# Eight-core conditioned transformer pair: projection tiles reordered, head outputs split out of PSUM, value products issued for two key tiles together

## Chip, cores and metric

One Trainium2 chip, all 8 cores, one launch. Each core has TensorE (PE), VectorE (DVE), ScalarE (ACT), GpSimd (POOL), SyncE (SP, here the issuer of nearly all DMAs) and 16 DMA engines; PEld is PE's weight load. The metric is the device time of the slowest core in microseconds, median of several runs.

## What is computed

Two transformer layers on x of shape (2, 2048, 512). A core works for one batch and owns 512 of its 2048 rows. It computes layer 0 for all 2048 rows (window attention over 128 rows, then a feed-forward part), then keys and values of layer 1 for all rows, and queries, attention and output for its own 512.

```python
# layer 0 (all 2048 rows): x2 = ff(window_attention(x)), with its residuals
# layer 1 (x2 is `hidden`; 16 heads of 32 columns)
h = _sln(hidden, w, ln_g, ln_b, Wg, bg, Wb, bb)
qkv = (h @ Wqkv.T + bqkv).reshape(B, N, num_heads, hd, 3)
q, k, v = (jnp.moveaxis(qkv[..., i], 2, 1) for i in range(3))
energy = jnp.einsum('bhqd,bhkd->bhqk', q, k)
att = jax.nn.softmax(energy, axis=-1) / D ** 0.5
out = jnp.moveaxis(jnp.einsum('bhqk,bhkd->bhqd', att, v), 1, 2).reshape(B, N, D)
h1 = out @ Wp.T + bp + hidden
return _sln(h1, w, ln_g, ln_b, Wg, bg, Wb, bb) + h1
```

## The kernel before

It is written engine by engine: each phase has a function per engine, and semaphores written by hand order them. Nothing is reordered by a scheduler. The phases are `window_attention`, `feed_forward`, `project_qkv`, `full_attention` and `output`. Products that need precision are made as three matmuls of rounded halves (`triple`, L72 to L74), with "hi" and "lo" parts.

`project_qkv` (L1195) makes 36 tiles of 128x512, listed in `TILES`: q of the own rows (4 tiles, by head group g), then k and v of four blocks b of 512 rows. A tile is 12 matmuls on PE. ACT evacuates it into `fh` (L1343), DVE makes the rest `fl` (L1402), and SP stores both. For head groups 0 and 1 they go by three DMAs within SBUF into the stacked operands `qst` and `kst`, counted by `early.back[g]`; for groups 2 and 3 to DRAM (`q_hl`, `k_hl`). `fh` and `fl` have a slot per g, so a k tile waits in `slot_free` until the DMAs of the last tile of that g have landed. Beside the tiles run the layer norm of the next rows (DVE statistics, POOL, PE transposes `turn`, ACT `affine`) at the steps in `STATS`, `NORM`, `TURN` and `LOAD`.

A softmax needs its row maxima ahead of the exponentials. `Lookahead` ("looks") makes them: one matmul of keys and queries (L1116) and one DVE maximum (L1135) each, three PSUM banks, 256 looks and 4 turns in all. 128 stand between the projection's matmuls (`LOOKS`), the rest in the attention.

`full_attention` (L1468) walks over 4 items (groups of 4 heads) and 16 key tiles each. For a key tile PE makes 4 scores (L1635, three PSUM banks), ACT 4 exponentials into `prob` (L1571, a ring of 4 key tiles), and PE, one key tile later, `values` (L1656): 4 products of 32 columns side by side, 8 instructions. The exponentials' sums over keys come in three ways: `PE_SUMS` by the same kind of product (L1640), `POOL_SUMS` added by POOL (L1549) and `DVE_SUMS` (last item) by DVE (L1608), with `add_sums` folding the accumulators in. After an item, ACT copies its values out of PSUM into `o` (L1557), DVE inverts the sums (L1581, two halves), multiplies (L1585), and `split_o` (L1594, L1596) makes the two halves for the output product at the key tiles in `SPLIT_O`. An exponential waits until `values` and POOL are done with the ring slot of four key tiles ago.

`output` (L1702) loads the own rows of x2 and the bias b_p in the last item, POOL adds them (L1764), PE adds them into the output product (L1857), and 12 pieces of the output product (9 of head groups 0 to 2, 3 additions of x2) stand between the last item's scores.

## Time and profile before

| | us |
|---|---|
| median of 3 runs (1050.97 to 1052.74) | 1052.37 |
| the profiled execution | 1051.16 |
| its span (slowest core, core 1; others 1044.3 to 1049.0) | 1049.4 |
| projection with looks, from 669.5 | 149.5 |
| attention, items 0 to 2, to 977.6 | 158.6 |
| last item, to the last sum at 1031.3 | 53.7 |
| output's tail | 18.1 |

The spans are between first and last instruction of a core; the profiled execution has 1.8 us around the span. A stage of the table ends where the next one's first PE instruction of that kind starts. Busy PE time counts a pipelined matmul in full (390 ns), while the next may start after 230 ns, so the starts tell the pace and the busy share does not.

### The profile page before, as it was taken

Reading aid. Unit: us, or ns where it says so; the run is one execution under the profiler, and the core shown is the slowest. Engines: PE = TensorE matmul, PEld = TensorE weight load, DVE = VectorE, ACT = ScalarE, POOL = GpSimd, SP = SyncE. Lnnn points to the kernel's source line nnn. Section 1 sums busy time; section 2 is a strip of 40 time slices with the busy share of each in tenths; the row PEclk is TensorE's granted clock in tenths of the full one; section 3 lists DMA queues with packets and bytes.
Section 4 is the critical chain, followed back from the end, with each engine's and each line's share of the span. In section 5 each row is a group of like instructions: output and inputs, shape, how many; then the busy total and the mean of one; then the engine's idle time right before and its main releaser. Section 6 shows DMA issues by size and latency. Waiting matters only on the chain.

```text
span 1049.4 us, 13357 instructions; the slowest of 8 cores (1044.3 to 1049.4 us)
## 1 busy us (share of the span) xinstructions
PE 987.9 (94%) x5037; PEld 720.3 (69%) x5037; DVE 652.2 (62%) x940; ACT 425.3 (41%) x1003; POOL 313.4 (30%) x213
## 2 busy tenths in 40 slices
PE   2899999999999999999999999969999999999997
PEld 2677777877877887887888788848788544444343
DVE  4787878788754543334233446338889756566994
ACT  2444444545643411221221123224521565666763
POOL 2011110121201132022011202212300597888781
PEclk9999999999999999999999999989999999999998
DMA  8803111411127301101100230393597207010101
GB/s 258 254 12 135 34 58 41 134 62 61 51 82 209 113 10 51 61 11 44 58 11 11 91 131 1 99 179 84 104 150 163 43 1 151 2 41 2 61 1 41
DMA packets 42954, 81.35 MB, mean 78 GB/s; under 512 B 4202, under 2 KB 4670, under 8 KB 42691
## 3 DMA queue, kind: packets, MB, share of 16 engines
q1 hardware_dynamic: 40484, 75.86, 26.8%
q10 hardware_dynamic: 2406, 4.63, 2.0%
q8 instruction: 40, 0.66, 0.3%
q14 instruction: 24, 0.20, 0.1%
HBM read 57.79 MB, written 14.75 MB: 69 GB/s over the span
## 4 chain that ended last, share of the span: by engine, by line
PE 76%; DVE 12%; DMA 5%; issue 3%; ACT 3%; SPq 1%; POOL 0%; DVEq 0%; ACTq 0%; POOLq 0%
PE psum L72 17%; PE psum L74 17%; PE psum L73 17%; PE psum L1116 6%; PE psum L1656 5%; PE psum L1635 5%; PE psum L1640 2%; DMA win_wqkv_raw<-in_w_qkv 2%; PE psum L711 1%; DMA all_qst<-qkv_fh 1%; PE psum L697 1%; PE psum L745 1%; DMA all_kst<-qkv_fl 1%; DVE all_mx L1135 1%; ACT l_prob L1571 1%
## 5 line engine op out<-in xcount | busy, mean ns | idle before, releaser
L1135 DVE TENSOR_REDUCE all_mx<-psum 128x1 f32<-128x512 f32 x256 | 163.4, 683 | 65.0 <-PE psum L1116 64.5
L1571 ACT ACTIVATE l_prob<-psum 128x512 f32<-128x512 f32 x256 | 133.4, 602 | 77.4 <-PE psum L1635 73.1
L912 ACT ACTIVATE ff_g<-psum,l_cols 128x512 f32<-128x512 f32 x64 | 44.0, 689 | 247.2 <-PE psum L74 247.2
L1549 POOL TENSOR_TENSOR l_acc<-l_acc,l_prob 128x2048 f32<-128x2048 f32 x30 | 139.0, 4634 | 17.0 <-ACT l_prob L1571 14.7
L948 DVE CAST ff_gh<-ff_g 128x512 fp32r<-128x512 f32 x64 | 34.8, 544 | 173.3 <-ACT ff_g L912 170.8
L72 PE MATMUL psum<-win_wqkv_hi,win_hl 128*128 128x512 f32 x192 | 81.1, 423 | 3.3 <-DVE win_hl L559 1.9
L72 PE MATMUL psum<-l_rows_hi,l_w_lo 128*128 128x512 f32 x208 | 83.5, 401 | 0.5 <-DVE l_w_lo L144 0.5
L73 PE MATMUL psum<-l_rows_lo,l_w_hi 128*128 128x512 f32 x208 | 81.8, 393 | 0.0
L74 PE MATMUL psum<-l_rows_hi,l_w_hi 128*128 128x512 f32 x208 | 81.8, 393 | 0.0
L1116 PE MATMUL psum<-all_kst,all_qst 96*128 96x512 f32 x192 | 76.7, 412 | 2.6 <-DMA all_kst<-qkv_fl 1.5
L74 PE MATMUL psum<-win_wqkv_hi,win_hh 128*128 128x512 f32 x192 | 77.7, 405 | 0.0
L73 PE MATMUL psum<-win_wqkv_lo,win_hh 128*128 128x512 f32 x192 | 77.6, 404 | 0.0
L72 PE MATMUL psum<-ff_w_hi,ff_gl 128*128 128x512 f32 x192 | 75.7, 394 | 0.0
L74 PE MATMUL psum<-ff_w_hi,ff_gh 128*128 128x512 f32 x192 | 74.9, 390 | 0.0
L73 PE MATMUL psum<-ff_w_lo,ff_gh 128*128 128x512 f32 x192 | 74.7, 389 | 0.0
L348 POOL TENSOR_TENSOR win_var<-win_ss,all_eps 128x1 f32<-128x1 f32 x20 | 7.1, 357 | 220.5 <-ACT win_sq L381 220.5
L1635 PE MATMUL psum<-all_qst,all_kst 98*128 98x512 f32 x192 | 70.8, 418 | 2.0 <-ACT l_prob L1571 1.9
L1656 PE MATMUL psum<-l_prob,l_v 128*32 128x512 f32 x512 | 68.4, 606 | 1.9 <-ACT l_o L1557 1.7
L424 ACT ACTIVATE win_pr<-psum,win_negmax 128x128 f32<-128x128 f32 x128 | 45.0, 378 | 56.7 <-DVE win_negmax L585 56.7
L1116 PEld LDWEIGHTS psum<-all_kst,all_qst 96*128 96x128 f32 x192 | 36.1, 188 | 30.2 <-DVE all_mx L1135 12.5
L1635 PEld LDWEIGHTS psum<-all_qst,all_kst 98*128 98x128 f32 x192 | 35.1, 188 | 28.4 <-ACT l_prob L1571 20.0
L904 POOL TENSOR_TENSOR ff_xo<-ff_xo,ff_xres 128x512 f32<-128x512 f32 x16 | 20.7, 1325 | 100.2 <-DVE ff_xo L999 100.2
(228 smaller groups left out, 2137.0 us busy)
## 6 DMA issues: line engine op xcount, KB each, us to landing
ff_w_raw<-in_w_ff SPq DMA_DIRECT2D x5, 1024.0 KB, 17.9
win_xres<-in_x SPq DMA_DIRECT2D x16, 256.0 KB, 2.9
x<-win_xo SPq DMA_DIRECT2D x16, 256.0 KB, 2.0
ff_xw<-x SPq DMA_DIRECT2D x16, 256.0 KB, 2.6
ff_xres<-x SPq DMA_DIRECT2D x16, 256.0 KB, 4.7
x<-ff_xo SPq DMA_DIRECT2D x16, 256.0 KB, 2.0
all_kst<-qkv_fh SPq DMA_DIRECT2D x16, 256.0 KB, 6.3
win_xw<-in_x SPq DMA_DIRECT2D x14, 256.0 KB, 3.1
```

The source lines that it names most:

```text
L72: pe.matmul(out, lhs[1], rhs[0], start=start, stop=False)
L73: pe.matmul(out, lhs[0], rhs[1], start=False, stop=False)
L74: return pe.matmul(out, lhs[0], rhs[0], start=False, stop=stop)
L424: e = act.activation(pr[:, h], score(h), ACT.Exp, bias=negmax[:, 4 * (h % 2) + h // 2:4 * (h % 2) + h // 2 + 1], accum_out=sums[:, h:h + 1])
L912: act.activation(g[:, c_ % 2], ps_f[c_ % 2], ACT.Gelu_apprx_tanh, bias=cols[:, COL["b_ff1"] + c_:COL["b_ff1"] + c_ + 1]).then_inc(gelu_don ...
L948: dve.tensor_copy(gh[:, p], g[:, p]).then_inc(gh_done, 1)
L1116: pe.matmul(self.bank(at), qst[0:96, h, t * P:(t + 1) * P], kst[0:96, h, block * D:(block + 1) * D], start=True, stop=True).then_inc(self. ...
L1135: dve.tensor_reduce(self.mx[:, p, col:col + 1], self.bank(at), AX.X, ALU.max).then_inc(self.done, 1)
L1549: pool.tensor_tensor(a, first, prob[:, kt % RING], ALU.add).then_inc(pool_done, 1)
L1571: act.activation(prob[:, kt % RING, h], ps_st[:, count(item, U, HG * kt + h) % BANKS, :], ACT.Exp).then_inc(exp_done, 1)
L1635: pe.matmul(ps_st[:, n % BANKS, :], kst[item % 3][:, h, kt * P:(kt + 1) * P], qst[item % 3][:, h, :], start=True, stop=True).then_inc(scor ...
L1656: mm = pe.matmul(ps_o[HD * h:HD * h + HD, :], v[kt // 8][:, item, kt % 8, HD * h:HD * h + HD], prob[:, kt % RING, h, :], start=kt == 0, st ...
```

## The change

Three parts, all behind the feed-forward phase.

1. `project_qkv`: the tiles of head groups 2 and 3 of q and of the first k block are moved behind those of groups 0 and 1, with the first v block between. `fh` and `fl` become a ring of six slots (`F_RING`). SP no longer waits for the last x2 stores ahead of its first q store, and the two DMAs of ones come after tile 8. The layer norm's first steps are one later, looks begin at tile 9 instead of 8, and at the end 10 tiles have six looks instead of 8. The own rows are loaded here too, POOL adds b_p, and SP stores them to a new tensor `x2b`, from which `output` loads.
2. `full_attention`: PE issues the values of two key tiles, and the sums that fall to it, in one run, at every even key tile (`add_pair`). Looks are shared out by `PER_TILE`, with one instead of three at key tiles 2 to 4 of items 1 and 2. In the last item DVE adds one pair instead of seven tiles, POOL 9 tiles instead of 5, PE 5 instead of 4.
3. The scaled output is written back into PSUM, and `split_o` reads it there, at key tile 4 of every next item. `o` is one buffer, and the next item's first sum waits for the split instead of for the multiplication.

The diff, cut to its core (in PE's loop the removed lines stand between the added ones):

```diff
-        RING = 4
-        at = early.work_at
-        fh = m.at("fh", [P, RING, D], F32R, at)
-        fl = m.at("fl", [P, RING, D], F32R, at + 4 * D * 4)
-        xw = m.at("xw", [P, RING, D], F32, at + 8 * D * 4)
-        xn = m.at("xn", [P, 2, D], F32, at + 12 * D * 4)
-        hf = m.at("hf", [P, 2, C, P], F32, early.qst_at[2])
+        RING, F_RING = 4, 6
+        at, row = early.work_at, D * 4
+        fh = m.at("fh", [P, F_RING, D], F32R, at)
+        fl = m.at("fl", [P, F_RING, D], F32R, at + F_RING * row)
+        xw = m.at("xw", [P, RING, D], F32, at + 2 * F_RING * row)
+        xn = m.at("xn", [P, 2, D], F32, early.qst_at[2])
+        hf = m.at("hf", [P, 2, C, P], F32, early.qst_at[2] + 2 * row)
+        bp = m.at("bp", [P, D], F32, early.gap_at + 256)
...
-        GROUPS = [("q", 0), ("k", 0), ("v", 0), ("k", 1), ("v", 1), ("k", 2), ("k", 3), ("v", 2), ("v", 3)]
-        TILES = [(kind, b, n) for kind, b in GROUPS for n in range(C)]
+        bp_loaded, own_done, own_stored = s("bp_loaded"), s("own_done"), s("own_stored")
+        GROUPS = [("q", 0, (0, 1)), ("k", 0, (0, 1)), ("q", 0, (2, 3)), ("v", 0, range(C)), ("k", 0, (2, 3))] + [
+            (kind, b, range(C)) for kind, b in (("k", 1), ("v", 1), ("k", 2), ("k", 3), ("v", 2), ("v", 3))]
+        TILES = [(kind, b, n) for kind, b, part in GROUPS for n in part]
...
-        STATS = {step: t for t, step in enumerate([0, 2, 4, 6, 9, 11, 13, 15, 16, 17, 18, 19])}
+        STATS = {step: t for t, step in enumerate([1, 3, 5, 7, 9, 11, 13, 15, 16, 17, 18, 19])}
...
-        LOAD = {NORM_AT[t - RING] + 1: t for t in range(RING, LN_TILES)}
+        OWN = range(LN_TILES, LN_TILES + K)
+        LOAD = {NORM_AT[t - RING] + 1: t for t in range(RING, LN_TILES + K)}
+        BIAS = {step + 3: t for step, t in LOAD.items() if t in OWN}
+        STORE = {step + 5: t for step, t in LOAD.items() if t in OWN}
...
-        LOOKS = [0] * 8 + [4] * 20 + [6] * 8
+        LOOKS = [0] * 9 + [4] * 17 + [6] * 10
...
-            kind, b, g = TILES[i]
-            if kind == "q":
+            if F_AT[i] < F_RING:
                 return
+            kind, b, g = F_TILES[F_AT[i] - F_RING]
             if g < 2:
-                eng.wait_ge(early.back[g], 48 * (b + 1))
+                eng.wait_ge(early.back[g], 48 * (b + 2))
             else:
-                eng.wait_ge(f_stored[g - 2], 32 * (b + 1))
+                eng.wait_ge(f_stored[g - 2], 32 * (b + 2))
...
-            for sem, count in before.more["stored"]:
-                sp.wait_ge(sem, count)
-            for g in range(2):
-                sp.dma_start(kst[g][3 * HD:3 * HD + 2].bitcast(F32).rearrange("o h t -> o (h t)"), ones_d).then_inc(early.ones_back[0], 16)
             for i in range(len(TILES)):
+                if i == 1:
+                    sp.wait_ge(*before.more["added"])
                 if i in LOAD:
+                    if LOAD[i] == 2 * K:
+                        for sem, count in before.more["stored"]:
+                            sp.wait_ge(sem, count)
                     load(sp, LOAD[i])
                 store(i)
+                if i in STORE:
+                    t = STORE[i]
+                    wait(sp, own_done, t - LN_TILES + 1)
+                    sp.dma_start(x2b[(t - LN_TILES) * P:(t - LN_TILES + 1) * P, :], xw[:, t % RING]).then_inc(own_stored, 16)
+                if i == 2 * C:
+                    for g in range(2):
+                        sp.dma_start(kst[g][3 * HD:3 * HD + 2].bitcast(F32).rearrange("o h t -> o (h t)"), ones_d).then_inc(early.ones_back[0], 16)
...
+                if i in BIAS:
+                    t = BIAS[i]
+                    if t == LN_TILES:
+                        pool.wait_ge(bp_loaded, 16)
+                    pool.wait_ge(x_loaded[t % RING], 16 * (t // RING + 1))
+                    pool.tensor_tensor(xw[:, t % RING], xw[:, t % RING], bp[:], ALU.add).then_inc(own_done, 1)
...
-    FIRST_LOOK, LOOKS = before.more["looked"], 3
-    LOOK_AT = [min(FIRST_LOOK + LOOKS * n, len(looks.slots)) for n in range(KT * ITEMS + 1)]
-    assert LOOK_AT[KT * END - 3] == len(looks.slots)
-    PE_SUMS = [(4, 6, 9, 12, 15)] * END + [(11, 13, 14, 15)]
-    DVE_SUMS = [()] * END + [(2, 3, 5, 7, 8, 10, 12)]
+    PER_TILE = ([3, 3, 3, 4] * 4 + [3, 3, 1, 1, 1] + [3] * 11 + [3, 3, 1, 1, 1] + [3, 4, 3, 4, 4, 4, 3, 3, 1])
+    LOOK_AT = [before.more["looked"]]
+    for n in range(KT * ITEMS):
+        LOOK_AT.append(LOOK_AT[n] + (PER_TILE[n] if n < len(PER_TILE) else 0))
+    assert LOOK_AT[-1] == len(looks.slots)
+    PE_SUMS = [(4, 6, 9, 12, 15)] * END + [(6, 9, 12, 14, 15)]
+    DVE_SUMS = [()] * END + [(2, 3)]
     POOL_SUMS = [[k for k in range(KT) if k not in PE_SUMS[i] + DVE_SUMS[i]] for i in range(ITEMS)]
     POOL_AT = [sum(len(k) - 1 for k in POOL_SUMS[:i]) for i in range(ITEMS + 1)]
-    POOL_END = KT - 2
+    DVE_PAIR = 10
...
-    SPLIT_O = {(END - 1, 12): 0, (END - 1, 13): 1, (END, 5): 2}
...
-                act.activation(o[item], ps_o, ACT.Copy).then_inc(o_copied, 1)
+                wait(act, on_done, item)
+                act.activation(o[:], ps_o, ACT.Copy).then_inc(o_copied, 1)
...
-                    if kt == 0 and h == 3 and item > 0:
+                    if kt == 0 and h == 1 and item > 0:
...
-                    dve.tensor_tensor(o[item], o[item], ps_sum, ALU.mult).then_inc(on_done, 1)
+                    dve.tensor_tensor(ps_sum, o[:], ps_sum, ALU.mult).then_inc(o_scaled, 1)
             def split_o(g):
-                wait(dve, score_mm, 2 * U)
-                wait(dve, on_done, g + 1)
                 if g == 0:
                     dve.wait_ge(*before.more["bias"])
-                dve.tensor_scalar(oh[:, g], o[g], bvs[:, g:g + 1], None, ALU.add).then_inc(o_split, 1)
-                wait(dve, o_split, 2 * g + 1)
-                dve.scalar_tensor_tensor(ol[:, g], o[g], bvs[:, g:g + 1], oh[:, g].bitcast(F32), ALU.add, ALU.subtract).then_inc(o_split, 1)
+                if g == 1:
+                    wait(dve, score_mm, 2 * U)
+                wait(dve, o_scaled, g + 1)
+                dve.tensor_scalar(oh[g], ps_sum, bvs[:, g:g + 1], None, ALU.add).then_inc(oh_done, 1)
+                wait(dve, oh_done, g + 1)
+                dve.scalar_tensor_tensor(ol[g], ps_sum, bvs[:, g:g + 1], oh[g].bitcast(F32), ALU.add, ALU.subtract).then_inc(on_done, 1)
...
-                if kt in (2, 3, 4) and item > 0:
+                if kt in (2, 3) and item > 0:
                     finish(item - 1, kt - 2)
-                if (item, kt) in SPLIT_O:
-                    split_o(SPLIT_O[item, kt])
+                if kt == 3 and item > 0:
+                    finish(item - 1, 2)
+                if kt == 4 and item > 0:
+                    split_o(item - 1)
...
+            def add_pair(item, kt):
+                if kt == 2 and item > 0:
+                    finish(item - 1)
+                if item == END and kt == DVE_PAIR:
+                    wait(pe, dve_done, DVE_OPS)
+                    add_sums(acc[:, (END + 1) % 2], False, False)
+                old, first = (item, kt - 2) if kt > 0 else (item - 1, KT - 2)
+                if old >= 0:
+                    for old_kt in (first, first + 1):
+                        if old_kt in PE_SUMS[old]:
+                            sums(old, old_kt)
+                    for old_kt in (first, first + 1):
+                        values(old, old_kt)
             for n, (item, kt) in enumerate(tiles):
                 a, b = LOOK_AT[n], LOOK_AT[n + 1]
-                cut = [min(a + k, b) for k in range(LOOKS)] + [b]
-                old, old_kt = (item, kt - 1) if kt > 0 else (item - 1, KT - 1)
+                cut = [min(a + k, b) for k in range(3)] + [b]
                 score(item, kt, 0)
                 if item == END:
                     beside(pe, kt)
                 looks.tensor(pe, cut[0], cut[1])
                 score(item, kt, 1)
-                if n > 0 and old_kt in PE_SUMS[old]:
-                    sums(old, old_kt)
-                if item == END and kt == POOL_END:
+                if kt % 2 == 0:
+                    add_pair(item, kt)
+                if (item, kt) == (END, KT - 1):
+                    sums(END, KT - 2)
                     wait(pe, pool_done, POOL_AT[ITEMS])
                     add_sums(acc[:, END % 2], False, False)
-                if item == END and kt == KT - 1:
-                    wait(pe, dve_done, DVE_OPS)
-                    add_sums(acc[:, (END + 1) % 2], False, False)
-                if kt == 2 and item > 0:
-                    finish(item - 1)
-                if n > 0:
-                    values(old, old_kt)
+                    values(END, KT - 2)
...
-                sp.dma_start(xres[:, t], x2[t * P:(t + 1) * P, :]).then_inc(xres_loaded[t], 16)
+                sp.dma_start(xres[:, t], x2b[t * P:(t + 1) * P, :]).then_inc(xres_loaded[t], 16)
...
-                wait(pe, xres_done, t + 1)
+                pe.wait_ge(xres_loaded[t], 16)
```

SP at the start of the projection. `x2<-ff_xo` are the last stores of the phase ahead, `qst` and `kst` the stacked queries and keys of head groups 0 and 1. Before:

```order
L842 DMA ff_xw<-x2 128x512 [waits ff_stored1,ff_xn_done]
...
L851 DMA x2<-ff_xo 128x512 [waits ff_x2_done] x4
L1296 DMA all_kst0_49<-ones_d 2x8192 [waits ff_stored1,ff_stored0]
L1296 DMA all_kst1_50<-ones_d 2x8192
L1284 DMA all_qst0_51<-qkv_fh_86 32x4x512 [waits qkv_fl_done]
...
L1267 DMA qkv_xw_88<-x2 128x512 [waits qkv_xn_done]
L1291 DMA q_hl<-qkv_fh_86 128x512 [waits qkv_fl_done]
L1291 DMA q_hl<-qkv_fl_87 128x512
...
L1287 DMA all_kst0_49<-qkv_fh_86 32x4x512 [waits qkv_fl_done]
```

And now:

```order
L851 DMA x2<-ff_xo 128x512 [waits ff_x2_done] x4
L1299 DMA all_qst0_51<-qkv_fh_86 32x4x512 [waits qkv_fl_done]
...
L1299 DMA all_qst1_52<-qkv_fh_86 32x4x512 [waits qkv_fl_done,ff_x2_done]
...
L1302 DMA all_kst0_49<-qkv_fh_86 32x4x512 [waits qkv_fl_done]
...
L1302 DMA all_kst1_50<-qkv_fh_86 32x4x512 [waits qkv_fl_done]
...
L1306 DMA q_hl<-qkv_fh_86 128x512 [waits qkv_fl_done]
```

The first stacked keys are stored right behind the first queries, no longer behind the DRAM stores of q, and the wait for the x2 stores (`ff_stored`) is gone from this place.

PE in the attention's item 0, two key tiles. L1116 (L1117 now) are looks, L1635 (L1671) scores, L1656 (L1692) values, L1640 (L1676) sums. Before:

```order
L1656 MATMUL psum<-l_prob,l_v_73 32x512 x4
L1116 MATMUL psum<-l_kst_75,all_qst_53 128x512
L1635 MATMUL psum<-all_qst_51,all_kst_49 128x512
L1116 MATMUL psum<-l_kst_75,all_qst_53 128x512
L1635 MATMUL psum<-all_qst_51,all_kst_49 128x512 x2
L1116 MATMUL psum<-l_kst_75,all_qst_53 128x512
L1635 MATMUL psum<-all_qst_51,all_kst_49 128x512
L1640 MATMUL psum<-l_prob,all_scale 32x512 x4
L1656 MATMUL psum<-l_prob,l_v_73 32x512 x4
```

And now:

```order
L1692 MATMUL psum<-l_prob,l_v_73 32x512 x8
L1117 MATMUL psum<-l_kst_75,all_qst_53 128x512
L1671 MATMUL psum<-all_qst_51,all_kst_49 128x512
L1117 MATMUL psum<-l_kst_75,all_qst_53 128x512
L1671 MATMUL psum<-all_qst_51,all_kst_49 128x512 x2
L1117 MATMUL psum<-l_kst_75,all_qst_53 128x512
L1671 MATMUL psum<-all_qst_51,all_kst_49 128x512
L1117 MATMUL psum<-l_kst_75,all_qst_53 128x512
L1671 MATMUL psum<-all_qst_51,all_kst_49 128x512
...
L1676 MATMUL psum<-l_prob,all_scale 32x512 x4
L1692 MATMUL psum<-l_prob,l_v_73 32x512 x8
```

The 32-column products stood after every 7 others; they now stand in runs twice as long, after every 14.

DVE around the last item, from the loading of the output weights on. Before:

```order
L1619 CAST l_wp_hi<-l_wp_raw 128x2048
L144 TENSOR_TENSOR l_wp_lo<-l_wp_raw,l_wp_hi 128x2048
L1581 RECIPROCAL psum<-psum 128x256 x2
L1608 TENSOR_TENSOR l_acc<-l_prob 128x2048
L1585 TENSOR_TENSOR l_o_99<-l_o_99,psum 128x512
L1594 TENSOR_SCALAR l_o_hi<-l_o_99,all_bvs 128x512
L1596 SCALAR_TENSOR_TENSOR l_o_lo<-l_o_99,all_bvs,l_o_hi 128x512
L1608 TENSOR_TENSOR l_acc<-l_acc,l_prob 128x2048 x5
```

And now:

```order
L1655 CAST l_wp_hi<-l_wp_raw 128x2048
L144 TENSOR_TENSOR l_wp_lo<-l_wp_raw,l_wp_hi 128x2048
L1615 RECIPROCAL psum<-psum 128x256 x2
L1619 TENSOR_TENSOR psum<-l_o,psum 128x512
L1642 TENSOR_TENSOR l_acc<-l_prob 128x2048
L1628 TENSOR_SCALAR l_o_hi_107<-psum,all_bvs 128x512
L1630 SCALAR_TENSOR_TENSOR l_o_lo_111<-psum,all_bvs,l_o_hi_107 128x512
```

Five of DVE's six adds of 128x2048 are gone, and the split reads PSUM.

## Rows read from the trace of the kernel before

**Rows 1.** Windows, core 1: us, busy (instructions) of PE, PEld, DVE, ACT, POOL; clock; DMA.
```profile
669.50:819.00 149.50, 138.49 (x610) 111.53 (x609) 110.73 (x189) 49.47 (x98) 29.08 (x42) 0.97 0.70 137
...
693.00:700.00 7.00, 1.66 (x6) 1.57 (x7) 2.98 (x6) 4.27 (x10) 1.96 (x3) 0.50 1.07 267
...
977.60:1031.30 53.70, 50.46 (x284) 21.01 (x284) 42.99 (x13) 33.88 (x65) 36.12 (x10) 1.00 0.10 30
```
**Rows 2.** PE's waits, 660 to 1050 us: total us, times, longest.
```profile
PE psum L1456 <- DVE qkv_xn L1394: 8.6, 1, 8.6
...
PE psum L1640 <- DVE l_o L1585: 2.3, 2, 1.1
PE psum L1656 <- ACT l_o L1557: 1.7, 3, 0.6
PE psum L1116 <- DMA all_kst<-qkv_fl: 1.5, 1, 1.5
...
PE psum L1109 <- DVE all_m L1141: 0.9, 1, 0.9
```
**Rows 3.** The chain that ended last, in the projection: start, us, what.
```profile
679.76 12.93 DMA all_qst<-qkv_fh
```
**Rows 4.** SP's timeline (issue times): the first q store and the last x2 stores.
```profile
671.89 4.07 SPq L851 DMA_DIRECT2D x<-ff_xo  x4
...
678.39 0.71 SPq L1284 DMA_DIRECT2D all_qst<-qkv_fh  x1
```
**Rows 5.** PE's timeline in the projection: start, us, line, operands; idle before in brackets.
```profile
669.53 0.39 PE L72 MATMUL psum<-l_rows_hi,l_w_lo 128*128 128x512 f32 x1
...
672.25 0.39 PE L72 MATMUL psum<-l_rows_hi,l_w_lo 128*128 128x512 f32 x1
...
698.34 1.11 PE L1456 MATMUL psum<-all_ident,qkv_xn 128*128 128x128 f32 x4 [8.64 <-DVE qkv_xn L1394]
...
702.53 0.40 PE L74 MATMUL psum<-l_rows_hi,l_w_hi 128*128 128x512 f32 x1
```
**Rows 6.** PE's timeline in item 0, four key tiles.
```profile
843.53 1.06 PE L1656 MATMUL psum<-l_prob,l_v 128*32 128x512 f32 x8
844.53 0.50 PE L1116 MATMUL psum<-l_kst,all_qst 96*128 96x512 f32 x1
844.87 0.39 PE L1635 MATMUL psum<-all_qst,all_kst 98*128 98x512 f32 x1
...
846.03 0.41 PE L1635 MATMUL psum<-all_qst,all_kst 98*128 98x512 f32 x1
846.44 1.06 PE L1656 MATMUL psum<-l_prob,l_v 128*32 128x512 f32 x8
...
849.35 1.07 PE L1640 MATMUL psum<-l_prob,all_scale 128*32 128x512 f32 x8
...
851.20 0.50 PE L1116 MATMUL psum<-l_kst,all_qst 96*128 96x512 f32 x1
```
**Rows 7.** ACT's timeline, the exponentials of one key tile.
```profile
845.30 2.07 ACT L1571 ACTIVATE l_prob<-psum 128x512 f32<-128x512 f32 x4 [0.84 <-PE psum L1635]
```
**Rows 8.** PE's timeline at key tile 5 of item 1, a sum.
```profile
886.91 1.94 PE L1640 MATMUL psum<-l_prob,all_scale 128*32 128x512 f32 x8 [1.13 <-DVE l_o L1585]
```
**Rows 9.** POOL's timeline: two adds of item 0, one of the last item.
```profile
843.56 9.32 POOL L1549 TENSOR_TENSOR l_acc<-l_acc,l_prob 128x2048 f32<-128x2048 f32 x2 [0.30 <-ACT l_prob L1571]
...
1008.81 5.47 POOL L1549 TENSOR_TENSOR l_acc<-l_acc,l_prob 128x2048 f32<-128x2048 f32 x1 [1.14 <-ACT l_prob L1571]
```
**Rows 10.** DVE's timeline in the last item.
```profile
993.51 4.73 DVE L1594 TENSOR_SCALAR l_o_hi<-l_o,all_bvs 128x512 fp32r<-128x512 f32 x1
999.86 23.14 DVE L1608 TENSOR_TENSOR l_acc<-l_acc,l_prob 128x2048 f32<-128x2048 f32 x5
```
**Rows 11.** PE's timeline: the last item's first and last run of 32-column products.
```profile
977.61 1.06 PE L1640 MATMUL psum<-l_prob,all_scale 128*32 128x512 f32 x8
...
1031.27 1.06 PE L1640 MATMUL psum<-l_prob,all_scale 128*32 128x512 f32 x8 [0.94 <-ACT l_prob L1571]
```

More of the change, by code:

```diff
@@ L1374, in scalar @@
                     act.wait_ge(hl_done, LN_TILES)
+                    act.wait_ge(own_stored, 16 * K)
+                    for sem, count in before.more["stored"]:
+                        act.wait_ge(sem, count)
                     early.load_qk(act, 2, q_hl, k_hl)
@@ L1390, in normalise @@
                 p = t % 2
+                if t == 0:
+                    for sem, count in before.more["stored"]:
+                        dve.wait_ge(sem, count)
                 wait(dve, mv_done, t + 1)
@@ L1753, in sync @@
             sp.wait_ge(out_stored, 16 * N)
[L1755 to L1764 removed]
         def gpsimd(pool):
[L1767 to L1768 removed]
+            pool.wait_ge(*before.more["scores"])
             pool.memset(ones[:], 1.0).then_inc(ones_set, 1)
@@ L1939, in _ @@
         def _(pool):
-            for phase in (win, ff, qkv):
+            for phase in (win, ff, qkv, att, last):
                 phase.gpsimd(pool)
-            att.gpsimd(pool, beside=last.more["first"]["gpsimd"])
-            last.gpsimd(pool)
         @block.scalar
```

86 lines of the change are left out of this document (40 added, 46 removed).

## The prediction, made before the change was timed

> **What bounds the kernel now.** I read the windows by stage first. The projection has PE busy 138.5 of 149.5 us at a mean clock of 0.97, with DMA at 0.70; the last item has 50.5 of 53.7 [rows 1]. Busy time counts overlapped matmuls in full, so I then read PE's waits and its timeline. One wait stands out: 8.6 us at a transpose of the projection [rows 2], PE idle until 698.34 [rows 5]. The chain of waits leads back from it to one DMA, the third of the first q tile's stacked stores, issued at 679.76 and 12.93 us on its way [rows 3]. The first k tile wants that tile's slot of `fh`; ACT stands still at it, DVE behind ACT, PE behind DVE. Afterwards the granted clock is 0.50 (the lower of the two levels, 1.2 GHz) between 693 and 700 [rows 1].
>
> In the attention PE is paced by its own instruction stream. A key tile with three looks starts its values at 843.53 and the next at 846.44, 2.91 us [rows 6]. Between lie seven 512-column matmuls of full width and one run of 32-column products. Full-width starts are 0.23 to 0.235 us apart there (five from 844.87 to 846.03), so 7 are 1.645 and the run costs 1.265. With a sum in it the run reaches from 849.35 to 851.20, 1.85, against 1.00 from 843.53 to 844.53 [rows 6]: a second group of products in a run costs 0.85. So a group costs 0.85 and every run another 0.41, before, behind and in the slower first matmul after it. That 0.41 is what pairing can save.
>
> **Part 1, projection.** Gone: the idle 8.6 us; the slow clock behind it, where a transpose group and 9 matmuls take 698.34 to 702.53 = 4.2 us [rows 5] against 0.45 + 9 x 0.227 = 2.5 at full clock, so 1.7; and the wait of the first look for stacked keys, 1.5 [rows 2]. Together 11.8. The pace behind the 0.227 is 12 matmuls in 672.25 - 669.53 = 2.72 us [rows 5].
>
> What is late next: with six slots, the first store whose landing anyone needs is that of k group 0, wanted by the first look in tile 9. PE is there at 669.5 + 9 x 2.72 + 3 x 0.45 + 0.7 = 696.1. The stacked stores can now start as soon as the x2 stores are issued, 671.89 + 4.07 = 676.0, and not at 678.4 [rows 4]. In the trace the third of six stacked stores landed at 692.7, 14.3 us after 678.4; I take it that all six were then through, 2.4 us each. Nine in order from 676.0 end at 697.5, a wait of 1.4. If the ninth took no longer than that 12.93 from its issue at about 681.5, there is none; if all twelve end together, at 704.6, it is 8.5. I take 2, since the order of issue is the likelier. Two more tiles with six looks, where PE needs 4.2 us and DVE six maxima and a rest, may cost 0.3. Part 1: 11.8 - 2 - 0.3 = **9.5 us gained**, bounds 3 and 11.8.
>
> At nothing I cost three edits. The own rows' four loads and four stores (2 MB) find 0.30 of the DMA engines' 149.5 us free [rows 1]; without that cover they would hold up the key loads for item 2, which ACT issues after waiting for them, and behind ACT the last v tiles, with three banks (12 us) of slack. POOL's four adds of 128x512 find it busy 29 of 149.5 us [rows 1]. DVE waits for the x2 stores ahead of its first normalisation, at most until about 678; queued behind are the `fl` of tile 2 and then PE's tile 5, 4 us later.
>
> **Part 2, items 0 to 2**, from the first score at 819.0 to 977.61 [rows 11], 158.6 us. The runs of 32-column products in this stretch were 15 + 16 + 16 = 47; now they stand at even key tiles only, 7 + 8 + 8 = 23. 24 x 0.41 = 9.9.
>
> Stalls that go: 2.3 us for DVE's multiplication ahead of the next item's first sum and 1.1 (two of the three waits for ACT's copy of `o`) [rows 2]. The sum now comes at key tile 6. DVE has until then 3.4 us of reciprocals, the multiplication, two split steps of some 0.7 and 5 looks instead of 9: about 9 us from the end of sums, and PE comes after some 11. The copy has two key tiles instead of one. Also the slow clock behind the first of these stalls (the products take 1.94 instead of 1.06 [rows 8], about 1.5 over the run), and 0.9 at the turn [rows 2]. Together 5.8. I add 1.5 for the tail of item 2, where ACT limits four key tiles without looks, now two.
>
> New waits: between two runs PE issues 14 full-width matmuls, 0.28 + 14 x 0.235 = 3.6 us, and ACT needs six exponentials at 0.52 (four are 2.07 [rows 7]) behind the first score: 845.30 - 844.53 = 0.77 to its start, so 4.0 to the end of the last. Most runs begin with products that don't need the last one, and hide the 0.4. Sums of key tiles 9 and 15 come first and do need it: 6 x 0.4 = 2.4 lost. In the key tiles with one look ACT limits too, 0.4 more.
>
> POOL: ten adds an item at 4.66 (9.32 for two [rows 9]) and some 0.05 between are 47.1, and the first waits for key tile 1. By the above an item takes PE 46 to 48. So POOL is as late as PE from here on; I take 0.5 lost. Part 2: 9.9 + 5.8 + 1.5 - 2.4 - 0.4 - 0.5 = **14 us gained**, bounds 4 (no gain from pairing) and 16.
>
> **Part 3, last item**, 977.61 to 1031.27 = 53.7 us [rows 11]. DVE's seven-tile sum goes. Five of its six adds took 23.14, and 4.73 of its time went to a split step [rows 10]; ACT waited 4 us for it. I walk through the pairs with the same numbers. The fold of item 2's POOL sum waits for POOL to 5.9 after the start (its tenth add), 1 us late. Then run and gap alternate: 8.6, 11.5, 13.4, 16.9, 18.8, 22.4, 25.1, 28.6, 32.2 (four groups at key tile 10), 35.8, 37.6, 42.3 (two additions of x2), 45.0. The sum of key tile 14 ends at 48.4. POOL's eighth add starts after the exponentials of key tile 13, at 43.3, its predecessor's end, and ends at 48.0, just in time. Fold, values, two scores and their exponentials, then the last sum at 52.0: **1.7 gained**. The bounds are -4 and +3.
>
> Here a rule bears on POOL's pace. The trace has its adds at 4.66 beside DVE's maxima and at 5.47 beside DVE's adds [rows 9], and DVE's split step of 128x512 took 4.73, a whole POOL add [rows 10]; I take 4.66, as DVE has one add left. The Trainium skill, "SBUF — State Buffer", section "Who interferes with whom", says that a DVE instruction with two SBUF inputs, or in a two-port mode, shares a lock with GpSimd, and one with at most one SBUF input does not. By that rule the new split, which reads PSUM, never meets POOL, and 4.66 stands. By the slower row eight adds would be 6.5 us longer.
>
> **The sum.** 9.5 + 14 + 1.7 = 25.2. The profiled execution took 1051.16 (1.2 under the median), so 1026.0 on its scale and **1027** on the median's. The output's tail of 18.1 us is untouched.
>
> **Rivals.**
> *The stacked stores are late.* All twelve end together, the first look waits 8.5 instead of 2, and the clock drops behind it as it did before: 6.5 + 1.7 = 8 more, 1035. For it: the third store took 12.93 us with only three stacked ones behind it [rows 3], so DMAs issued later do take part of its time. Against: here the k tile's stores are awaited five tiles after their issue, not two.
> *Pairing saves nothing.* If the 0.41 belongs to a key tile and not to a run, or ACT's chain fills it, part 2 and 3 lose 9.9 and 2: 1039. Against it: the run with a sum in it costs only 0.85 more [rows 6].
> *POOL becomes the bound.* At 4.85 an add instead of 4.66, 38 adds are 7 us longer and ACT's ring waits with them: 1034.
> *Slower.* The same mechanism at the pace beside DVE's adds. With 38 adds in the path, the gain of 25 is used up at 4.66 + 25 / 38 = 5.3 us an add; at 5.47 with gaps the kernel ends at 1027 + 38 x 0.81 = 1058. It would need DVE's split and maxima to slow POOL as two-input adds do. Its adds at 4.66 beside maxima speak against it.
> *It does not do what it says*: stalls move on, and the total stays within 0.2% (about what a measurement can tell from no change).
>
> **Chances.** Forecast (1021 to 1033) 0.60; late stores 0.12; POOL bound 0.13; no gain from pairing 0.08; unchanged 0.03; slower 0.04. Faster by over 0.2%: 0.93; within: 0.03; slower: 0.04. The range reaches from a full gain with no new waits (11.8 + 16 + 3 = 31, so near 1020) to the third rival's 1039: 1019 to 1039.
>
> **What would show it.** Right: no wait of several us at an L1456 transpose and no granted clock of 0.50 in the projection, which lasts 140 us; pairs of key tiles 5.3 to 5.5 us long without a sum; items of 46 to 48 us; POOL nearly without idle time in items 0 to 2. Wrong: a wait of the first look above 5 us; runs of 32-column products that end with 0.4 us per key tile as before; waits of ACT for POOL above 1 us each; in the last item, PE waiting for POOL's last add by more than 1 us.

## The result, and the profile after

The changed kernel takes 1042.34 us (median of 4 runs, 1041.71 to 1042.46), the kernel before 1052.28 beside it: a ratio of 0.9906 (95% interval 0.9889 to 0.9923), 9.9 us faster. The forecast was 1027, with a range from 1019 to 1039: the sign is right, the size is less than half.

The stage table comes from TensorE's timeline of each core: the projection runs from its first matmul to the first score, the attention from there to the end of its last values. The page of before was core 1's, that of after is core 0's. In some runs below half of the cores show a lower granted clock, so "at full clock" marks the median of the runs in which every core's mean was at least 0.98, and where it is not said all runs count.

| | before, core 1 | before, median of 8 | after, core 0 | after, median of 8 |
|---|---|---|---|---|
| projection | 149.4 | 149.3 | 150.8 | 146.6 |
| attention | 214.2 | 212.7 | 206.6 | 206.6 |

So the projection gave 2.7 us by the medians where 9.5 were forecast, the attention 6.1 where 14 + 1.7 were.

TensorE's longest waits after the change; columns: total, times, longest, in us. The 8.6 us at the transpose [rows 2] are gone. In their place stands a wait of looks for DVE's maxima. The first look's wait for stacked keys is 0.6.

```profile
PE psum L1117 <- DVE all_mx L1136: 7.2, 3, 5.8
PE psum L72 <- ACT l_v L1368: 1.7, 1, 1.7
...
PE psum L1671 <- ACT l_prob L1605: 1.0, 4, 0.3
...
PE psum L1117 <- DMA all_kst<-qkv_fl: 0.6, 1, 0.6
```

TensorE's timeline around the first looks, which answers to [rows 5]:

```profile
693.76 0.50 PE L1117 MATMUL psum<-all_kst,all_qst 96*128 96x512 f32 x1 [0.63 <-DMA all_kst<-qkv_fl]
...
702.64 0.79 PE L1117 MATMUL psum<-all_kst,all_qst 96*128 96x512 f32 x1 [5.80 <-DVE all_mx L1136]
703.23 1.05 PE L1490 MATMUL psum<-all_ident,qkv_xn 128*128 128x128 f32 x4
```

Three looks fit into their banks, the fourth waits 5.8 us, on every core (5.79 to 5.82). DVE and GpSimd in the same stretch:

```profile
701.44 0.55 DVE L1427 TENSOR_SCALAR qkv_xn<-qkv_xw,qkv_mv,qkv_rstd 128x512 f32<-128x512 f32 x1 [11.68 <-POOL qkv_rstd L1335]
701.90 0.68 DVE L1136 TENSOR_REDUCE all_mx<-psum 128x1 f32<-128x512 f32 x1
```

```profile
687.75 0.56 POOL L1335 TENSOR_TENSOR qkv_rstd<-qkv_var,all_half 128x1 f32<-128x1 f32 x1
699.25 0.10 POOL L1360 MEMSET qkv_cleared_mark<- 128x1 f32 x1 [10.95 <-issue]
...
700.80 0.55 POOL L1335 TENSOR_TENSOR qkv_rstd<-qkv_var,all_half 128x1 f32<-128x1 f32 x1
```

Read backwards: the fourth look waits for the first one's maximum, which stands behind a normalisation on DVE, which wants GpSimd's `rstd`, and GpSimd has done nothing for 10.95 us. At step 5 it waits for six stacked stores (`early.back[0]`, now 96 where it was 48) and then clears the semaphores of the first block. The chain that ended last shows the same: one DMA, then GpSimd's queue (POOLq, L1359 is the clearing) until the memset of L1360 at 699.25.

```profile
678.19 15.53 DMA all_kst<-qkv_fl
...
693.80 0.05 POOLq L1359
```

So GpSimd waited until 693.7 and then cleared for some 5.4 us. Behind the stall the clock is at its lower level: the windows show a granted clock of 0.51 over 6.4 us, with 17 matmuls.

```profile
693.00:702.60 9.60, 3.21 (x13) 2.19 (x12) 1.16 (x3) 0.69 (x2) 2.01 (x4) 0.97 1.06 240
702.60:709.00 6.40, 6.36 (x17) 5.11 (x18) 3.92 (x7) 2.13 (x5) 1.97 (x3) 0.51 0.39 99
```

In the attention, one pair of item 1, which answers to [rows 6]:

```profile
896.58 1.06 PE L1676 MATMUL psum<-l_prob,all_scale 128*32 128x512 f32 x8
897.46 1.90 PE L1692 MATMUL psum<-l_prob,l_v 128*32 128x512 f32 x16
899.29 0.50 PE L1117 MATMUL psum<-all_kst,all_qst 96*128 96x512 f32 x1
899.63 0.40 PE L1671 MATMUL psum<-all_qst,all_kst 98*128 98x512 f32 x1
...
901.78 0.91 PE L1671 MATMUL psum<-all_qst,all_kst 98*128 98x512 f32 x2
902.53 0.39 PE L1117 MATMUL psum<-all_kst,all_qst 96*128 96x512 f32 x1
902.76 0.42 PE L1671 MATMUL psum<-all_qst,all_kst 98*128 98x512 f32 x1
903.11 1.48 PE L1692 MATMUL psum<-l_prob,l_v 128*32 128x512 f32 x9
```

The run lasts from 896.58 to 899.29, 2.71; the gap from there to 903.11 is 3.82. Its 14 full-width matmuls would take 3.5 (0.34 behind the run, 12 x 0.235, 0.33 ahead of the next). The difference is in the two scores at 901.78, which take 0.75 to the next start and not 0.47. ScalarE's exponentials in that gap start 0.44 behind the first score and follow each other without a break:

```profile
900.07 4.03 ACT L1605 ACTIVATE l_prob<-psum 128x512 f32<-128x512 f32 x8 [2.56 <-PE psum L1671]
```

There are eight scores in a gap and three banks for them, so the last score waits for the fifth exponential: 899.63 + 0.44 + 5 x 0.504 = 902.59, and it starts at 902.76. As TensorE's own idle time this is nearly nowhere to be seen (1.0 us above). The weight loads of the scores wait for exponentials 114 times in the attention:

```profile
PEld psum L1671 <- ACT l_prob L1605: 30.7, 114, 0.8
```

By itself that row proves little: in the kernel before it was 26.2 us in 64 waits. With exponentials of half the width (`half_exp` below) it falls to 7.2 us in 23 waits.

A pair without a sum takes 5.67 us, two single key tiles took 2 x 2.91 = 5.82: 0.15 saved, not 0.41.

### The profile page after: what moved, and what is told of

Read it like the earlier page. It is cut to its first block, busy times and chain, and to the rows that moved or that the text cites. A ratio compares the mean times of both kernels' runs of the same rounds, so it can differ in the third digit from the quotient of the medians.

```text
span 1040.7 us, 13392 instructions; the slowest of 8 cores (1033.8 to 1040.7 us)
## 1 busy us (share of the span) xinstructions
PE 986.7 (95%) x5045; PEld 721.8 (69%) x5045; DVE 617.5 (59%) x935; ACT 422.9 (41%) x1003; POOL 325.6 (31%) x217
## 4 chain that ended last, share of the span: by engine, by line
PE 76%; DVE 10%; DMA 4%; issue 3%; POOL 2%; ACT 2%; ACTq 1%; SPq 1%; POOLq 0%; DVEq 0%
PE psum L72 18%; PE psum L74 17%; PE psum L73 17%; PE psum L1671 6%; PE psum L1117 5%; PE psum L1692 5%; PE psum L1676 2%; POOL l_acc L1584 2%; DMA win_wqkv_raw<-in_w_qkv 2%; PE psum L711 2%; DMA all_kst<-qkv_fl 1%; ACTq L1192 1%; PE psum L745 1%; PE psum L697 1%; DMA qkv_xw<-x 1%
## 5 line engine op out<-in xcount | busy, mean ns | idle before, releaser
L1584 POOL TENSOR_TENSOR l_acc<-l_acc,l_prob 128x2048 f32<-128x2048 f32 x34 | 158.4, 4658 | 15.7 <-ACT l_prob L1605 11.6
L1605 ACT ACTIVATE l_prob<-psum 128x512 f32<-128x512 f32 x256 | 130.7, 618 | 66.1 <-PE psum L1671 64.8
L1117 PE MATMUL psum<-all_kst,all_qst 96*128 96x512 f32 x192 | 76.2, 416 | 7.9 <-DVE all_mx L1136 7.2
L1671 PE MATMUL psum<-all_qst,all_kst 98*128 98x512 f32 x192 | 75.4, 433 | 0.7 <-ACT l_prob L1605 0.5
L1692 PE MATMUL psum<-l_prob,l_v 128*32 128x512 f32 x512 | 61.2, 594 | 0.0
L1671 PEld LDWEIGHTS psum<-all_qst,all_kst 98*128 98x128 f32 x192 | 35.2, 188 | 34.9 <-ACT l_prob L1605 22.7
L1117 PEld LDWEIGHTS psum<-all_kst,all_qst 96*128 96x128 f32 x192 | 37.0, 193 | 25.7 <-DVE all_mx L1136 10.0
```

What stands on the lines that cost most here:

```text
L1117: pe.matmul(self.bank(at), qst[0:96, h, t * P:(t + 1) * P], kst[0:96, h, block * D:(block + 1) * D], start=True, stop=True).then_inc(self. ...
L1584: pool.tensor_tensor(a, first, prob[:, kt % RING], ALU.add).then_inc(pool_done, 1)
L1605: act.activation(prob[:, kt % RING, h], ps_st[:, count(item, U, HG * kt + h) % BANKS, :], ACT.Exp).then_inc(exp_done, 1)
L1671: pe.matmul(ps_st[:, n % BANKS, :], kst[item % 3][:, h, kt * P:(kt + 1) * P], qst[item % 3][:, h, :], start=True, stop=True).then_inc(scor ...
L1692: mm = pe.matmul(ps_o[HD * h:HD * h + HD, :], v[kt // 8][:, item, kt % 8, HD * h:HD * h + HD], prob[:, kt % RING, h, :], start=kt == 0, st ...
```

## Experiments

The experiments ran in four groups, on three chips; at full clock the kernel before took 1051.2, 1050.9, 1051.6 and 1053.0 us beside them, and the changed kernel was not timed again. So small differences are read from the traces. Stage times are medians over the cores; an item's time is from the run at its key tile 2 to the next item's.

**`clear_late`: GpSimd's clearing out of the way.**

```
-                if i == 5:
+                if i == 22:
                     pool.wait_ge(fl_done, 1)
-                    pool.wait_ge(early.back[0], 96)
+                    pool.wait_ge(early.back[0], 144)
                     for sem in ended:
```

> The changed kernel, with GpSimd's clearing of the ended semaphores (and its wait for stacked stores ahead of it) moved from step 5 to step 22 of the projection. Theory (the missed step is what is queued behind this wait): GpSimd no longer holds back rstd, DVE's normalisation and the looks' maxima; TensorE's idle 5.8 us at 702.6 and the half clock behind it (some 1.7) go, the projection takes 140 us instead of 147 (median of the cores), the time is 1035 us (1033 to 1037). Rival (something else, stacked stores or DVE's own load, is as late at that place): the stall stays within 2 us of its size, the time is 1041.

Measured: 1032.5 us, ratio 0.9827 (0.9814 to 0.9841). The projection takes 138.6 instead of 146.6, 8.0 less; the 5.8 us are gone, TensorE waits 0.9 in all for maxima, and the clock stays up:

```profile
693.00:702.60 9.60, 9.46 (x43) 7.40 (x42) 7.42 (x13) 3.42 (x7) 1.99 (x3) 1.00 1.08 221
702.60:709.00 6.40, 6.40 (x32) 5.17 (x31) 5.75 (x10) 3.50 (x7) 1.95 (x3) 1.00 0.71 233
```

So what stands at one step of an engine that is busy a fifth of this stage cost 8.0 of the 10.7 us that the change could gain there.

**`wait_only`: is it the wait or the clearing?**

```
                 if i == 5:
                     pool.wait_ge(fl_done, 1)
                     pool.wait_ge(early.back[0], 96)
+                if i == 22:
+                    pool.wait_ge(early.back[0], 144)
                     for sem in ended:
```

> The changed kernel, with GpSimd's wait for the stacked stores of k tile 0 still at step 5 of the projection, but the clearing of the semaphores behind it moved to step 22. It tells the wait (6.0 us of the 10.95 in which GpSimd did nothing for others) from the clearing (4.9). Theory (the sum of the two is too long for three look banks, the wait alone isn't): DVE's normalisation comes at 696.5 instead of 701.4, TensorE waits under 1 us for a look's bank, the projection takes 139.5 us (138.5 to 141) instead of 147. Rival (the wait alone does it): a stall above 3 us stays, 144.

Measured (one run): 1033.4 us, projection 138.5. GpSimd still waits there:

```profile
693.57 1.29 POOL L1341 TENSOR_TENSOR l_rows_lo<-qkv_hf,l_rows_hi 128x512 fp32r<-128x512 f32 x1 [5.58 <-DMA all_kst<-qkv_fl]
```

but is through in time for the looks. Of the 10.95 us the wait alone costs nothing, and the longest wait of a look for a maximum is 0.9. It takes the clearing behind it to run past what three banks can hold. The clearing alone, with the old count of 48, was not tried. In the changed kernel's trace all six stacked stores of q had landed by 687.7 (the last issued at 676.2, 11.5 us on its way), ahead of GpSimd's arrival at this wait at 688.3, so the old count would have held nothing up. An estimate from these rows: the clearing would have ended near 693.7, about where `wait_only` goes on, at no cost.

**`before_late20`: did the clearing cost as much before?** The kernel before, clearing at step 20 (and waiting for 144).

> The kernel before, with the clearing moved from step 5 to step 20 of its projection. Theory (there the clearing falls behind the slot that the stacked q stores hold, and adds its own part to the late normalisation of tile 3): a gain of 0 to 3 us, the 8.6 us at the transpose stay; 1050.5. Rival (the clearing was a cost of its own there too, as large as in the changed kernel): 8 us or more.

Measured: ratio 1.0003 (0.9989 to 1.0016). The clearing cost nothing in the kernel before: TensorE stood still for the slot of `fh` anyway (9.0 us at the transpose in this run), and no look was waiting. It became dear in the changed kernel, where that stall is gone; by the estimate above the raised count has its part in it.

**`no_pairs`: the values one key tile at a time.**

```
-                old, first = (item, kt - 2) if kt > 0 else (item - 1, KT - 2)
+                old, old_kt = (item, kt - 1) if kt > 0 else (item - 1, KT - 1)
...
-                if kt % 2 == 0:
-                    add_pair(item, kt)
+                add_pair(item, kt)
```

> The changed kernel, with the values issued one key tile at a time again (at every key tile, as before), all else as changed. Theory (in the gap between two runs ScalarE's chain of exponentials on three score banks is the limit, so a pair saves 0.15 us with looks beside it and loses 0.2 in the last item): 18 pairs x 0.15 - 7 x 0.2 = 1.3 us slower than the changed kernel, 1044 (1042 to 1046). Rival (the prediction's 0.41 us per run of 32-column products): 24 x 0.41 + 2 = 12 us slower, 1054.

Measured: 1041.2 us at full clock (4 of 12 runs, 1040.9 to 1042.8), and on the cores at full clock 208.1 us of attention against the changed kernel's 206.6. The rival's 12 us are out by far. The pairs are worth 1.5 us of attention, and in the time no difference from the changed kernel's 1042.3 can be told. The single run and its gap stand as before, 1.00 and 1.91:

```profile
891.16 1.07 PE L1692 MATMUL psum<-l_prob,l_v 128*32 128x512 f32 x8
892.16 0.50 PE L1117 MATMUL psum<-all_kst,all_qst 96*128 96x512 f32 x1
...
894.07 1.06 PE L1676 MATMUL psum<-l_prob,all_scale 128*32 128x512 f32 x8
```

**`half_exp`: exponentials of half the width.** It leaves out half of them, but for the first four key tiles.

```
+                    part = D if item == 0 and kt < RING else D // 2
-                    act.activation(prob[:, kt % RING, h], ps_st[...], ACT.Exp)
+                    act.activation(prob[:, kt % RING, h, 0:part], ps_st[..., 0:part], ACT.Exp)
```

> The changed kernel, with every exponential of the attention over 256 of its 512 columns, but for the first four key tiles of item 0; what stands in the other half is left from those. Theory (exponentials limit the gap between runs): pairs with six looks fall from 5.67 to 5.35 us, the gap to 0.34 + 12 x 0.235 + 0.33 = 3.5; in the last item a gap falls from 4.0 to 3.6. Rival (DVE's maxima, or the order of the instructions alone): 5.67 stays in the stretches with looks.

Measured (one run, 1032.5 us): 5.32 us for a pair with six looks, item 1 takes 47.0 instead of 50.1. The gap is the 3.47 of the matmuls alone:

```profile
895.56 1.92 PE L1693 MATMUL psum<-l_prob,l_v 128*32 128x512 f32 x16
897.41 0.50 PE L1117 MATMUL psum<-all_kst,all_qst 96*128 96x512 f32 x1
...
900.88 1.06 PE L1677 MATMUL psum<-l_prob,all_scale 128*32 128x512 f32 x8
```

With this ScalarE's chain is shown to fill the gaps with six looks. Those with seven stay at 3.84, above their 3.73: something else is there. In the last item, where the output product's matmuls stand in the place of looks, the gap falls from 4.02 to 3.73, so there the chain is the limit too.

**`score_first`: the chain started one matmul earlier.**

```
-                looks.tensor(pe, cut[1], cut[2])
-                score(item, kt, 2)
+                if kt % 2 == 0:
+                    score(item, kt, 2)
+                    looks.tensor(pe, cut[1], cut[2])
+                else:
+                    looks.tensor(pe, cut[1], cut[2])
+                    score(item, kt, 2)
```

> The changed kernel, with the first score behind a paired run ahead of the look that stood before it: ScalarE can start its chain one matmul (0.235 us) earlier, DVE one later. Theory (exponentials limit): pairs with six looks take 5.45 instead of 5.67 us, those with seven hardly less, 20 pairs give 2 to 4 us: 1039. Rival (DVE's maxima on three look banks limit): pairs get 0.1 to 0.2 longer, 1045. If neither limits: 1042.

Measured: 1042.1 at full clock (6 of 13 runs): the expected 1039 failed, and so did the rival's 1045. In the trace the rival holds for one kind of gap: those with seven looks grow from 3.85 to 4.09, those with six stay (3.79 after 3.81), and the attention is 2.3 us longer (208.9). ScalarE did start 0.54 instead of 0.78 us behind the run, but two looks now stood between the first score and the second, and the second exponential came late: eight took 4.24 (897.09, core 2) instead of 4.03. Hence the next run.

**`look_after`: both scores ahead of their looks.**

```
+                if kt % 2 == 0:
+                    score(item, kt, 2)
+                    looks.tensor(pe, cut[1], cut[2])
+                    score(item, kt, 3)
+                    looks.tensor(pe, cut[2], cut[3])
...
```

> The changed kernel, with both scores behind a paired run one place earlier, each with its look or looks behind it (score, look, score, look, and not look, score, look, score; in score_first two looks stood between these scores, and the second exponential came 0.2 us late). Theory (from a run's end to the next run, five exponentials of 0.52 us and their start bound the gap): in pairs with six looks the gap is 3.58 instead of 3.82 us, some 14 such pairs give 2.8 us: 1039.5 (1038.5 to 1041). Rival (the looks' own order or DVE's maxima bound it): 1042, gaps of 3.8 stay.

Measured: 1040.1 at full clock (7 of 11 runs, 1038.5 to 1042.1), attention 205.4. With six looks a pair takes 5.43, as expected:

```profile
898.84 1.92 PE L1692 MATMUL psum<-l_prob,l_v 128*32 128x512 f32 x16
900.70 0.50 PE L1671 MATMUL psum<-all_qst,all_kst 98*128 98x512 f32 x1
901.04 0.40 PE L1117 MATMUL psum<-all_kst,all_qst 96*128 96x512 f32 x1
...
904.27 1.06 PE L1676 MATMUL psum<-l_prob,all_scale 128*32 128x512 f32 x8
```

Item 1 gets 1.3 shorter (48.8), but gaps with seven looks grow from 3.85 to 4.09, and take part of it back. There a look waits (822.28, two in 0.84 us):

```profile
822.28 1.00 PE L1117 MATMUL psum<-l_kst,all_qst 96*128 96x512 f32 x2
823.12 0.64 PE L1671 MATMUL psum<-all_qst,all_kst 98*128 98x512 f32 x2
...
824.15 1.06 PE L1692 MATMUL psum<-l_prob,l_v 128*32 128x512 f32 x8
```

**`look_half_max`: the same with DVE's maxima of half the width** (`self.bank(at)[:, 0:256]` in the attention, so those maxima leave out half of the keys).

> look_after with DVE's maxima of the attention's looks over 256 of their 512 columns (the maxima of items 1 to 3 are then partly of half the keys). It asks what bounds the gaps with seven looks, 4.09 us in look_after. Theory (DVE's maxima on three look banks): they fall to 0.34 + 13 x 0.235 + 0.33 = 3.73. Rival (the exponentials bound these too): 4.0 to 4.1 stay; the gaps with six looks are 3.57 either way.

Measured: gaps with seven looks of 3.73, with six 3.57 as before. So in this order DVE's maxima bound the gaps with seven looks and ScalarE's exponentials those with six. For the changed kernel's own order half-width maxima were not tried; that its 3.84 is DVE's too is an inference.

```profile
820.29 0.50 PE L1672 MATMUL psum<-all_qst,all_kst 98*128 98x512 f32 x1
...
822.52 0.63 PE L1117 MATMUL psum<-l_kst,all_qst 96*128 96x512 f32 x2
...
824.02 1.49 PE L1693 MATMUL psum<-l_prob,l_v 128*32 128x512 f32 x12
```

**`last_single`: single key tiles in the last item alone.**

```
+                if item == END and kt > 0:
+                    first, n = kt - 1, 1
...
-                if kt % 2 == 0:
+                if kt % 2 == 0 or item == END:
                     add_pair(item, kt)
```

> The changed kernel, with the values of the last item's own key tiles issued one key tile at a time, those of items 0 to 2 in pairs. Theory (without looks a pair only loses): from the kernel without any pairs, the last item is 1.2 us shorter: 1041. Rival (0.41 us for every run): 8 more runs, 3.3 us longer, 1045.5.

Measured: 1040.25 us (4 runs, 1037.2 to 1041.6), attention 205.6, 1.0 less. In the changed kernel a pair of the last item takes 992.31 - 986.44 = 5.87, here two key tiles 2 x 2.83 = 5.66. First the changed kernel, then this one:

```profile
986.44 1.92 PE L1692 MATMUL psum<-l_prob,l_v 128*32 128x512 f32 x16
988.29 0.96 PE L1671 MATMUL psum<-all_qst,all_kst 98*128 98x512 f32 x3
...
992.31 1.07 PE L1676 MATMUL psum<-l_prob,all_scale 128*32 128x512 f32 x8
```

```profile
976.77 1.07 PE L1692 MATMUL psum<-l_prob,l_v 128*32 128x512 f32 x8
977.77 0.96 PE L1671 MATMUL psum<-all_qst,all_kst 98*128 98x512 f32 x3
...
979.60 1.07 PE L1692 MATMUL psum<-l_prob,l_v 128*32 128x512 f32 x8
```

**`no_wp_lo`: what slows GpSimd at the end of item 2.** In the changed kernel its last four adds there take 21.36, against 18.75 for four others, beside DVE's cast and subtraction for `wp`:

```profile
926.68 18.75 POOL L1584 TENSOR_TENSOR l_acc<-l_acc,l_prob 128x2048 f32<-128x2048 f32 x4
...
952.43 21.36 POOL L1584 TENSOR_TENSOR l_acc<-l_acc,l_prob 128x2048 f32<-128x2048 f32 x4 [1.99 <-ACT l_prob L1605]
```

```profile
959.21 3.59 DVE L1655 CAST l_wp_hi<-l_wp_raw 128x2048 fp32r<-128x2048 f32 x1
962.83 6.54 DVE L144 TENSOR_TENSOR l_wp_lo<-l_wp_raw,l_wp_hi 128x2048 fp32r<-128x2048 f32 x1
```

```
-                    weights.rest_lo(dve, 0)
+                    dve.wait_ge(weights.hi_done, 1)
+                    dve.tensor_scalar(wp.lo[:], wp.raw[:], 0.0, None, ALU.mult).then_inc(weights.lo_done, 1)
```

It leaves out the low part of `wp`.

> The changed kernel, with DVE's subtraction of two tiles in SBUF (the low part of wp, 6.54 us, beside GpSimd's last adds of item 2) replaced by a multiplication of one of them by zero; the low part of wp is left out of the output. Theory (GpSimd's adds of 5.38 and 6.43 us there are slowed by the two-input instruction): all four adds behind 952 take 4.57 to 4.65 us, the first sum of the last item waits for none of them, item 2 takes 1.0 us less (51.0, or 52.0 where the clock had dropped), the time is 1041. Rival (any DVE instruction over 2048 columns slows GpSimd): adds above 5 us stay.

Measured (one profiled execution): the four adds take 20.29, item 2 takes 51.3 on cores that keep their clock, 0.65 less than 51.95, and TensorE waits for none of them. So the adds gave a third of what was expected, and the item two thirds. Which DVE instruction slows which add stands in the traces. Here are the third and the fourth add in the changed kernel, then the fourth in this one:

```profile
961.86 5.37 POOL L1584 TENSOR_TENSOR l_acc<-l_acc,l_prob 128x2048 f32<-128x2048 f32 x1
...
967.37 6.42 POOL L1584 TENSOR_TENSOR l_acc<-l_acc,l_prob 128x2048 f32<-128x2048 f32 x1
```

```profile
961.30 5.36 POOL L1584 TENSOR_TENSOR l_acc<-l_acc,l_prob 128x2048 f32<-128x2048 f32 x1
```

The third add starts 0.94 us ahead of the cast's end and takes 0.8 longer than the usual 4.57. The fourth starts 2.0 ahead of the subtraction's end (969.37) and takes 1.85 longer; beside the multiplication, which ends 0.95 after its start, it takes 0.8 longer. The second add (957.15, 4.56) isn't slowed, though the cast began in its middle. So an add that starts during one of these instructions waits for its end, whether that reads one tile or two, and the other way round the DVE instruction is the one that gets long. One time of this kernel, at full clock, is 1044.1, which decides nothing.

**Versions that beat both.** `best1` is `clear_late`, `look_after` and `last_single` together.

> Clearing at step 22, scores ahead of their looks behind a run, and single key tiles in the last item, together. Theory: 1032.5 - 2.8 - 1.2 = 1028.5 us (1027 to 1031), 0.978 of the kernel before. Rival: the two edits in the attention give nothing beside the first, 1032.5.

Measured: 1031.7 us, ratio 0.9787 (0.9733 to 0.9840), attention 205.1: 2.4 less than in `clear_late`, of which 0.8 show in the time. That is outside the expected 1027 to 1031: `look_after` had given 1.2 us of attention and not the 2.8 that stand in the sum. `best2` keeps the new order to gaps with six looks, by a list of key tiles (`SIX`).

> Clearing at step 22, single key tiles in the last item, and the scores ahead of their looks only behind those runs whose gap has six looks (with seven, look_after's gaps grew from 3.85 to 4.09). Theory: best1 less 4 x 0.24 in item 0 and 0.5 in item 2 = 1.4 us shorter in the attention (203.6 us from the first score to the last run), 1029.5 to 1030.5. Rival (item 0 and item 2 lose elsewhere what their gaps gain): 205 as in best1.

Measured: 1029.6 us (6 runs, 1027.5 to 1031.0), ratio 0.9775 (0.9732 to 0.9818), attention 203.6, as worked out ahead. That is 12.8 us below the changed kernel's 1042.3 and 22.0 below the one before beside it at full clock (1051.6).

## Why the prediction was right or wrong

**Part 1 (9.5 gained; 2.7 measured).** What was to go went: there is no wait at the transposes any more, and the clock is at its upper level where it had dropped. The first look, booked with a wait of 2 us, waited 0.6, and the rival of late stores is out: the ninth stacked store landed at 678.19 + 15.53 = 693.7, 20.8 us after the first was issued (672.9), 2.3 us each where 2.4 were forecast. With the clearing out of the way the gain is 149.3 - 138.6 = 10.7, more than the 9.5 forecast. The step that failed is "At nothing I cost three edits": a fourth, GpSimd's wait for 96 instead of 48, wasn't costed at all. The wait alone costs nothing (`wait_only`); with what is queued behind it (some 5 us of clearing, the low rows, the next `rstd`, behind them DVE's normalisation and the maxima, behind those TensorE's fourth look) it made 5.8 us of idle time, and with the clock at its lower level behind it 8.0 us in all.

**Part 2 (14 gained).** On the two page cores it gained 8.9: from the first score, 817.18, to the run in key tile 0 of the last item, 966.84, are 149.7 us, against 158.6; by the medians of the cores it is 149.6 against 157.1. The failed step is "Most runs begin with products that don't need the last one, and hide the 0.4". What waits in a gap isn't the run but the last score ahead of it, which needs its bank and so the fifth exponential, whatever the run begins with. Only 0.14 of the 0.41 is really the run's (1.86 for sixteen products against 2 x 1.00), and the rest, its slow edges, is filled by ScalarE's chain. The forecast had "5.3 to 5.5 us" for a pair; it was 5.67, and 5.33 with short exponentials. Without any pairs the attention is 1.5 us longer, where the forecast's own terms (9.9 less 2.4 and 0.4, and 2 in the last item) make it 9.1. That is 7.6 of the 9.6 us by which parts 2 and 3 fell short. `last_single` divides it: the pairs of items 0 to 2 save 208.1 - 205.6 = 2.5, where 7.1 were forecast, and those of the last item cost 1.0, where 2 were to be gained. Of the rest of the 9.6, 1.5 is a slow clock that was on the profiled core's item 1 before (55.4 against 53.8 us on six of the other cores) and not in the median.

The rival "Pairing saves nothing" named the right mechanism, "or ACT's chain fills it", with a chance of 0.08. Its argument against, that a second group in a run costs only 0.85, was no evidence: it prices a longer run and says nothing of the gap behind it. The time came out beyond this rival's 1039, as it fell together with part 1's miss.

**Part 3 (1.7 gained).** From the run with the last sum of item 2 to the last sum it took 1021.88 - 966.84 = 55.0 us on core 0, where 53.7 [rows 11] and 52.0 were the numbers before and forecast: 1.3 lost, not 1.7 gained. Without looks the gap of a pair is bound by the same chain, 4.0 us, more than two gaps of single key tiles (2 x 1.83): pairing loses 1.0 us here. The failed step is the same: the walk through the pairs had gaps of 2.9 to 3.6 (4.7 at the two additions of x2), without the fifth exponential in them.

**GpSimd (0.5 lost, rival at 1034).** It is not the bound in items 0 and 1: four of its adds take 18.75 and it idles before some. At the end of item 2 it was slowed, by 2.6 us over four adds, which cost 0.65 of item 2 (`no_wp_lo`). For the new split the rule held as applied: its two steps take 0.74 and 0.75 beside an add of 4.59, where one took 4.73 before [rows 10]. The forecast had applied the rule on shared ports to the new split alone, and not looked at what else DVE does beside those adds, though the split of `wp` stood there before, too.

## What to carry to other kernels

When an edit raises a count that an engine waits for, list what is queued behind the waiting instruction on that engine and follow it to the critical engine, even where the engine is idle four fifths of the time; a stall that is removed elsewhere can be the cover that made it free. When work is grouped to save a cost per group, redo the producer's and consumer's chain over the longer gap with the number of buffers there are: here eight scores, three banks and five exponentials of 0.5 us decided, and the saving of 0.41 us per run shrank to 0.15. The matmuls' own idle time doesn't show such a chain (1.0 us), and the waits of the weight loads are there without it too; what showed it was making the suspected instructions shorter and reading the gap again.
